# LayerNorms of three token tiles taken as two tiles and then one, in a two-block transformer tower

**Trace summary.** How to read it: one execution, slowest core, us unless ns; L and a number is a source line. 1 busy time by engine, 2 the same in 40 slices (tenths; PEclk the granted TensorE clock), 3 DMA queues, 4 the chain that set the end, 5 groups by cost and what they waited for, 6 DMA issues and landing times.

```text
span 307.0 us, 6537 instructions
## 1 busy us (share of the span) xinstructions
PE 280.8 (91%) x2618; PEld 252.0 (82%) x2618; DVE 201.0 (65%) x463; ACT 168.1 (55%) x332; POOL 60.3 (20%) x58
## 2 busy tenths in 40 slices
PE   8799998989999999899999999988789799898991
PEld 5797876869778989899998999777577687888891
DVE  2594728785765685855442884647669789566985
ACT  1385866456787265539663870751355648836420
POOL 0352302210923231100000000203132241010601
PEclk9999999997999999899999999999999999999997
DMA  6990430000000160030230411101100000000001
GB/s 218 353 321 1 112 143 1 2 0 2 2 0 2 23 235 3 2 105 0 79 102 2 152 46 62 58 4 29 29 2 0 2 2 0 3 0 2 0 25 35
DMA packets 6925, 16.59 MB, mean 54 GB/s; under 512 B 1164, under 2 KB 3888, under 8 KB 6896
## 3 DMA queue, kind: packets, MB, share of 16 engines
q1 hardware_dynamic: 5840, 15.05, 14.9%
q10 hardware_dynamic: 1056, 1.13, 1.3%
HBM read 15.29 MB, written 0.88 MB: 53 GB/s over the span
## 4 chain that ended last, share of the span: by engine, by line
PE 70%; DVE 11%; ACT 7%; issue 5%; DMA 3%; POOL 2%; ACTq 1%; POOLq 0%; DVEq 0%
PE R L530 6%; PE R L531 6%; PE R L532 6%; PE G L537 6%; PE G L623 5%; PE R L650 4%; PE G L541 4%; PE G L538 4%; PE G L539 4%; PE G L540 4%; PE R L684 4%; DMA cols_sb<-in_cols 3%; ACT hid_tmp L985 3%; POOL rs L1484 2%; PE G L634 2%
## 5 line engine op out<-in xcount | busy, mean ns | idle before, releaser
L985 ACT ACTIVATE hid_tmp<-G,hcols_sb 128x288 f32<-128x288 f32 x84 | 37.1, 493 | 44.5 <-PE G L541 37.9
L530 PE MATMUL R<-w_parts,hid_hi 128*96 128x192 f32 x216 | 54.9, 254 | 0.7 <-DVE hid_lo L1251 0.7
L531 PE MATMUL R<-w_parts,hid_hi 128*96 128x192 f32 x216 | 54.6, 253 | 0.0
L532 PE MATMUL R<-w_parts,hid_lo 128*96 128x192 f32 x216 | 54.4, 252 | 0.0
L1484 POOL TENSOR_TENSOR rs<-shifted_var,mhalf 96x3 f32<-96x3 f32 (+3 forms) x13 | 14.1, 1084 | 156.0 <-DVE shifted_var L1113 155.8
L1251 DVE TENSOR_TENSOR hid_lo<-hid_tmp,hid_hi 128x576 fp32r<-128x576 f32 x33 | 25.0, 768 | 24.5 <-ACT hid_hi L997 24.4
L530 PEld LDWEIGHTS R<-w_parts,hid_hi 128*96 128x96 f32 x216 | 35.1, 162 | 1.4 <-issue 1.3
L531 PEld LDWEIGHTS R<-w_parts,hid_hi 128*96 128x96 f32 x216 | 35.1, 163 | 0.0
L532 PEld LDWEIGHTS R<-w_parts,hid_lo 128*96 128x96 f32 x216 | 35.1, 162 | 0.0
L537 PE MATMUL G<-XT_hi,w_parts 128*128 128x288 f32 x72 | 23.2, 323 | 1.6 <-DVE XT_hi L1182 1.2
L997 ACT ACTIVATE hid_hi<-hid_tmp 128x576 fp32r<-128x576 f32 x33 | 22.6, 685 | 1.1
(11 more groups left out here) (179 smaller groups left out, 701.3 us busy)
## 6 DMA issues: line engine op xcount, KB each, us to landing
raw_w<-in_ew SPq DMA_DIRECT2D x4, 768.0 KB, 4.3
raw_w<-in_ew SPq DMA_DIRECT2D x4, 576.0 KB, 3.7
keys<-in_x SPq DMA_DIRECT2D x3, 288.0 KB, 5.3
keys<-in_x SPq DMA_DIRECT2D x1, 864.0 KB, 10.5
raw_w<-in_mw SPq DMA_DIRECT2D x1, 768.0 KB, 15.1
raw_w<-in_fw SPq DMA_DIRECT2D x1, 768.0 KB, 4.3
brows_sb<-in_brows SPq DMA_DIRECT2D x1, 675.5 KB, 12.6
values<-in_conv_w ACTq DMA_DIRECT2D x2, 288.0 KB, 4.5
```

Source lines behind the costliest of these rows:

```text
L530: mm(o, w[0], m[0], start=start, stop=False)
L531: mm(o, w[0], m[1], start=False, stop=False)
L532: return mm(o, w[1], m[0], start=False, stop=stop)
L985: out_of(turn, A(tmp[:, u, :], gbanks(turn, 128, BLOCK)[:, u, :], ACT.Gelu, bias=hcols_sb[:, bias, 2 * i + u:2 * i + u + 1]))
```

**Starting point.**

| quantity | value |
|---|---|
| median of three executions | 310.36 us (309.74 to 315.93) |
| the profiled execution | 309.03 us, span 307.0 us |
| mean granted TensorE clock | 0.981 of full speed |
| TensorE busy | 280.8 us, 91% |
| VectorE busy | 201.0 us, 65% |
| ScalarE busy | 168.1 us, 55% |
| GpSimd busy | 60.3 us, 20% |
| chain that ended last | TensorE 70%, VectorE 11%, ScalarE 7%, issue 5%, DMA 3%, GpSimd 2% |

**Reference program.**

```python
h = tok(x)                                     # patches, position table
h = _layernorm(h + attn0(h))                   # 12 heads, (1 + A + A*A/2) normalised
y = h + softmax_attn(ln1(h))                   # first half of L0_ffn
y = y + mlp(y)                                 # hidden 768, exact gelu
y = y + sum_e comb[e] * expert_e(ln2(y))       # 4 experts, top 2
h = _layernorm(h + y)
h = _layernorm(h + single_head_attn(h))        # one head of 192
x1 = h + attn(n1(h))                           # two halves of the batch, own gains
h = _layernorm(h + x1 + mlp(n2(x1)))           # three widths summed for the second half
```

**Modification.** The projection `p` of a block signals after its second tile (`projected`) and after its third. VectorE adds the residual to the first two tiles, takes their statistics and hands their variance over; the third tile follows in `st`. GpSimd takes two powers, one for two tiles and one for the third. `n` normalises two tiles after the first power and one after the second. For "ln2" and "b", whose first two tiles already had their statistics early, mean, variance and power now follow them at once. The last norm ("d", second block) was in two parts before. The transposes of `x 2` start on two tiles. The four engine lists and `IDLE` are new: `IDLE` had 41 matmuls in 18 places and has 66 in 26.

```diff
 IDLE = {
-    ("k", 0, 0): 6, ("W", 0, 1, 2): 4, ("q", 1, 0): 2, ("W", 1, 0, 0): 1, ("T", 1, 0, 2): 1, ("x", 2, 1): 4,
-    ("x", 3, 0): 4, ("h", "E0", 0, 0): 3, ("x", 3, 1): 1, ("t2", 0): 1, ("s2", 1): 2, ("W", 3, 0, 1): 1,
-    ("T", 3, 0, 2): 2, ("v", 3, 1, 0): 1, ("T", 3, 1, 2): 2, ("h", "F", 0, 0): 1, ("x", 6, 1): 1,
-    ("h", "V1", 1, 0): 4,
+    ("k", 0, 0): 5, ("T", 0, 1, 2): 4, ("x", 1, 1): 6, ("h", "M", 0, 0): 1, ("x", 2, 1): 3, ("h", "M", 1, 0): 2,
+    ("x", 3, 0): 6, ("gate", 0): 1, ("x", 3, 1): 4, ("s", "E0", 0): 1, ("h", "E0", 1, 2): 3, ("s2", 0): 2,
+    ("z2", 0): 2, ("s2", 1): 5, ("q", 3, 0): 1, ("t2", 1): 1, ("vt", 3, 0): 3, ("W", 3, 0, 1): 5, ("h", "F", 0, 0): 3,
+    ("O", 3, 1): 2, ("p", 3, 1): 3, ("h", "F", 1, 0): 1, ("h", "F", 1, 2): 2, ("h", "V1", 1, 0): 3,
+    ("h", "V1", 1, 1): 1, ("s", "V1", 1): 1,
 }
...
 def project_out(a, b):
...
-                last.then_inc(full, 1)
+                    if t > 0:
+                        last.then_inc(projected if t == 1 else full, 1)
...
             def statistics(norm, b):
-                ts = range(b * BTILES, (b + 1) * BTILES)
+                t = b * BTILES + 2
                 if norm in NORM_OF.values():
-                    a = {n: a for a, n in NORM_OF.items()}[norm]
-                    wait_emptied(dve, ("p", a, b))
-                    row_statistics(Y, ts)
+                    turn = ("p", {n: a for a, n in NORM_OF.items()}[norm], b)
+                    wait_full(dve, turn)
+                    out_of(turn, v.tensor_tensor(Y[:, t, :], gslots(turn, TILE, BTILES)[:, 2, :], RB[:, t, :], ALU.add))
+                    wait_emptied(dve, turn)
+                    row_statistics(Y, [t])
...
-                deviations(norm, ts[2:] if (norm, b) == LAST_NORM else ts)
+                deviations(norm, [t])
...
-                ts = range(b * BTILES, (b + 1) * BTILES)
-                if (norm, b) == LAST_NORM:
-                    dve.wait_ge(rstd, NORM_NO[norm, b] + 2)
-                    ts = ts[2:]
-                else:
-                    dve.wait_ge(rstd, NORM_NO[norm, b] + 1)
-                normalise_tiles(dst, src, i, ts)
+                first = b * BTILES
+                if (norm, b) != LAST_NORM:
+                    if not residual:
+                        dve.wait_ge(rstd, RSTD_NO[norm, b] + 1)
+                    normalise_tiles(dst, src, i, range(first, first + 2))
+                if not residual:
+                    dve.wait_ge(rstd, RSTD_NO[norm, b] + 2)
+                normalise_tiles(dst, src, i, [first + 2])
...
             def add_projection(a, b):
                 turn = ("p", a, b)
-                wait_full(dve, turn)
+                g = gslots(turn, TILE, BTILES)
+                first = b * BTILES
                 wait_resid(f"A{a}", b)
-                out_of(turn, v.tensor_tensor(Y[:, bt(b), :], gslots(turn, TILE, BTILES), RB[:, bt(b), :], ALU.add))
+                dve.wait_ge(projected, PROJ_NO[turn] + 1)
+                ins = v.tensor_tensor(Y[:, first:first + 2, :], g[:, 0:2, :], RB[:, first:first + 2, :], ALU.add)
...
+                row_statistics(Y, range(first, first + 2))
+                dve.wait_ge(dve_step, steps[0])
+                deviations(NORM_OF[a], range(first, first + 2))
...
             def inverse_deviation(norm, b):
                 n = NORMS[norm]
-                parts = [(0, BTILES)] if (norm, b) != LAST_NORM else [(0, 2), (2, BTILES)]
-                for i, (lo, hi) in enumerate(parts):
+                for ready, no, lo, hi in ((pair_stats, PAIR_NO, 0, 2), (third_stats, THIRD_NO, 2, BTILES)):
                     at = slice(b * BTILES + lo, b * BTILES + hi)
-                    pool.wait_ge(stats, NORM_NO[norm, b] + 1 + i)
+                    pool.wait_ge(ready, no[norm, b] + 1)
                     g.tensor_tensor(rs[:, 0:n, at], shifted_var[:, 0:n, at], mhalf[:, 0:n, lo:hi], ALU.pow).then_inc(rstd, 1)
```

More of the change, by code:

```diff
@@ L230 @@
 LAST_NORM = ("d", 1)
-NORM_NO, NORMED_FIRST, NORMED = {}, {}, {}
+NORMED_FIRST, NORMED = {}, {}
 _at = 0
@@ L236, with _norm @@
     if _p[0] == "n":
-        NORM_NO[_p[1:]] = len(NORM_NO)
         NORMED_FIRST[_p[1:]] = _at
+def _norm(piece):
+    if piece[0] == "p" and piece[1] in NORM_OF:
+        return (NORM_OF[piece[1]], piece[2])
+    if piece[0] == "s" and piece[1:] in NORM_BEHIND:
+        return (NORM_BEHIND[piece[1:]], piece[2])
+    return None
+PAIR_NO = {n: i for i, n in enumerate([_norm(p) for p in VECTOR_ORDER if _norm(p)])}
+THIRD_NO = {n: i for i, n in enumerate([p[1:] for p in VECTOR_ORDER if p[0] == "st"])}
+RSTD_NO = {n: 2 * i for i, n in enumerate([_norm(p) for p in POOL_ORDER if _norm(p)])}
+PROJ_NO = {p: i for i, p in enumerate([p for p in ORDER if p[0] == "p"])}
+PLAIN_NO = {p: i for i, p in enumerate([p for p in VECTOR_ORDER if p[0] == "p" and p[1] == 1])}
 WIDTH = {"V1": KEEP[1], "V2": KEEP[2]}
@@ L394, in tower @@
         o_ready = sem("o_ready")
-        stats = sem("stats_ready")
+        pair_stats = sem("pair_statistics_ready")
+        third_stats = sem("third_tile_statistics_ready")
+        projected = sem("projected_tiles")
+        summed = sem("summed_tiles")
         rstd = sem("rstd_ready")
@@ L573, in tokens_to_channels @@
                     wait_emptied(pe, ("c", b))
-                elif k == 2:
-                    wait_emptied(pe, ("p", 1, b))
                 g = gbanks(turn, 128, BLOCK)
                 for t in range(BTILES):
+                    if k == 2 and t == 0:
+                        pe.wait_ge(summed, PLAIN_NO["p", 1, b] + 1)
+                    elif k == 2 and t == 2:
+                        wait_emptied(pe, ("p", 1, b))
                     if k not in (0, 2):
@@ L1112, in deviations @@
                     link(v.tensor_scalar(shifted_var[:, 1, at], var, 1.0 + EPS, EPS * EPS, ALU.mult, ALU.add))
-                v.tensor_scalar(shifted_var[:, 0, at], var, EPS, None, ALU.add).then_inc(stats, 1)
+                v.tensor_scalar(shifted_var[:, 0, at], var, EPS, None, ALU.add).then_inc(
+                    pair_stats if len(ts) == 2 else third_stats, 1)
             def statistics(norm, b):
-                ts = range(b * BTILES, (b + 1) * BTILES)
+                t = b * BTILES + 2
                 if norm in NORM_OF.values():
-                    a = {n: a for a, n in NORM_OF.items()}[norm]
-                    wait_emptied(dve, ("p", a, b))
-                    row_statistics(Y, ts)
+                    turn = ("p", {n: a for a, n in NORM_OF.items()}[norm], b)
[3 more added lines that the diff above has]
+                    row_statistics(Y, [t])
                 else:
@@ L1125, in statistics @@
                     dve.wait_ge(rfree, BTILES * (SECOND_NO["s", *rnd] + 1))
-                    row_statistics(RB if norm == "b" else Y, ts[2:])
+                    row_statistics(RB if norm == "b" else Y, [t])
                 dve.wait_ge(dve_step, steps[0])
-                deviations(norm, ts[2:] if (norm, b) == LAST_NORM else ts)
+                deviations(norm, [t])
             def normalise_tiles(dst, src, i, ts):
@@ L1230, in add_projection @@
                 turn = ("p", a, b)
-                wait_full(dve, turn)
+                g = gslots(turn, TILE, BTILES)
+                first = b * BTILES
                 wait_resid(f"A{a}", b)
-                out_of(turn, v.tensor_tensor(Y[:, bt(b), :], gslots(turn, TILE, BTILES), RB[:, bt(b), :], ALU.add))
+                dve.wait_ge(projected, PROJ_NO[turn] + 1)
+                ins = v.tensor_tensor(Y[:, first:first + 2, :], g[:, 0:2, :], RB[:, first:first + 2, :], ALU.add)
+                if a == 1:
+                    ins.then_inc(summed, 1)
+                else:
+                    link(ins)
+                if a == 1:
+                    wait_full(dve, turn)
+                    out_of(turn, v.tensor_tensor(Y[:, first + 2, :], g[:, 2, :], RB[:, first + 2, :], ALU.add))
+                    return
+                row_statistics(Y, range(first, first + 2))
+                dve.wait_ge(dve_step, steps[0])
+                deviations(NORM_OF[a], range(first, first + 2))
             def hidden_lower(rnd, b, i):
@@ L1269, in second_sum @@
                         row_statistics(RB if norm == "b" else Y, range(t - 2, t))
+                        dve.wait_ge(dve_step, steps[0])
+                        deviations(norm, range(t - 2, t))
                         if (norm, b) == LAST_NORM:
-                            dve.wait_ge(dve_step, steps[0])
-                            deviations(norm, range(t - 2, t))
-                            dve.wait_ge(rstd, NORM_NO[norm, b] + 1)
+                            dve.wait_ge(rstd, RSTD_NO[norm, b] + 1)
                             normalise_tiles(H, Y, 0, range(t - 2, t))
```

**Predicted.** The prediction took TensorE, busy 280.8 of 307.0 us, to bound the kernel. 5 us recoverable against 1.5 us charged for fillers made about 3.5 us less: 306.8 us, range 301.5 to 312.0.

**Outcome.** The edit saved 1.4% of the run time.

The kernel after takes 305.38 us (median of four executions, 304.86 to 305.88) against 310.05 us: a ratio of 0.9859, 95% interval 0.9827 to 0.9892. The profiled execution took 304.86 us, its span is 302.8 us.

The account below looks back on a forecast made before the run.

Parts of the forecast that it names:

- The power for the first two tiles comes about 1.5 us earlier: Norm behind a projection: first two tiles start 0.66 us earlier, their sum, statistics and power about a third shorter; 1.5 us together.
- The chains from projection to transposes shorten by about 8 us in all: Four norms at 1.1 us, 0.9 for each half of n2, 0.4 for ln2 and b: about 8 us shorter.
- 5 us are recoverable from the gaps, with the idle matmuls (fillers) that stood in them: TensorE's gaps: of the 8 us shorter chains 5 us count, since TensorE works on other pieces meanwhile.
- 25 more fillers cost 1.5 us net: TensorE: 25 added idle matmuls take 5 to 8 us, mostly in gaps idle anyway; 1.5 us charged.
- GpSimd has room for 11 more powers: GpSimd, 20% busy, was claimed to have room for the 11 added powers; no time charged.
- The way to the other side, fillers ahead of ready work and engines made late (314.5 us): Fillers and new lists delay TensorE: 6 us added, 2 recovered, about 314.5 us; chance 0.10 for slower by over 2%.

**Why the prediction was right in its number and wrong in its account.**

The change made the kernel 1.4% faster (310.05 us before, or 309.74 us without one execution of 315.93 us, and 305.38 us after), and 306.8 us with a range of 301.5 to 312.0 us had been forecast. The main cause has two halves of about equal size, 2 to 2.5 us each. The first is TensorE's clock, which the added idle matmuls keep up: the kernel before with just twelve more of them took 307.2 to 308.0 us where the clock stood at 0.992 to 0.993, and the kernel before beside it 309.2 to 310.9 us at 0.981 to 0.987. The second half, down to 305.4 us at the same clock, is the rest of the change (the kernel after was timed apart from the other runs): the norms in two parts, the lists made for them and the places of the idle matmuls in these lists. The parts are needed for it: the new lists and idle matmuls with norms of three tiles took 311.9 us at a clock of 0.993, 6.5 us more than the kernel after; VectorE waited 11.0 us for GpSimd's powers there, 2.8 us in the kernel after. Whether the new lists are needed as much is not shown: the two parts in the old lists with the twelve idle matmuls took 309.1 to 310.3 us, but at a clock of 0.980 to 0.983, where the kernel before takes 308.9 to 310.1 us. At 0.993 that would be 306 to 307.5 us, an estimate from 0.27 us for each 0.001 of clock, at which the kernel with twelve more idle matmuls gained between 0.987 and 0.992.

**The power for the first two tiles comes about 1.5 us earlier.** Right: for the second half of norm "a" it ended 4.58 instead of 6.09 us after the projection's start.

**The chains from projection to transposes shorten by about 8 us in all.** Too much where it can be read: over the six norms behind a projection the way to the transposes fell by 5.1 us, where 4 x 1.1 + 2 x 0.9 = 6.2 had been forecast. In one of the six VectorE's new list put 1.2 us of other work ahead of the normalisation and 0.2 us were left.

**5 us are recoverable from the gaps, with the idle matmuls (fillers) that stood in them.** This is the step that failed. Between 15 us and the end of TensorE's work idle time fell by 7.2 us (16.5 to 9.3), but fillers grew by 8.7 us (12.0 to 20.7); together they are 1.5 us more than before. The time fell because the rest of TensorE's work took less of it, 251.4 instead of 257.1 us, of which 3.4 us are two stretches at half clock that are gone.

**25 more fillers cost 1.5 us net.** Wrong in the count and in the sign. The new list has 71, so 30 were added. Without any behind the first projection, the kernel after took 308.1 to 311.2 us, at clocks of 0.963 to 0.975. It was 0.7 us ahead at 123 us, then met a stretch at half clock at 122 to 127 us and was 1.0 us behind at 191 us; one stretch cost 1.7 us. So fillers do have a price, as the prediction supposed: at the same 0.27 us for each 0.001, the kernel without them would take about 303 us at 0.993, some 2 us less than the kernel after. What the prediction left out is the clock that they return, some 5 us by this estimate. Their places count as much as their number: with the 41 of before in their old places the kernel after took 309.2 and 309.9 us at a clock of 0.987, more than the 308.1 us without them at 0.974. The page of the kernel before had hinted at the clock: its clock line has a 7 and an 8 in its 40 slices, its mean was 0.981, and yet no term of the sum was about it. The Trainium skill, in "TensorE: Matmul & The Clock Gate", section "What's actually happening", puts it as "the default state is throttled, and activity releases the throttle"; the trace agrees as far as the first stretch of the kernel before goes, which began at 70 us behind a wait of 1.34 us.

**GpSimd has room for 11 more powers.** Right: 24 instead of 13, 65.1 instead of 60.3 us busy, and no wait of TensorE's names it.

**The way to the other side, fillers ahead of ready work and engines made late (314.5 us).** It did not come. New lists with whole norms (311.9 us) were late with waits on normalised tiles, 5.0 us of them. The nearest thing to it was the 41 fillers of before in the new lists: the last transpose for the second half of "ln2" started at 124.65 us with them and at 122.73 us without any, before the clock had fallen once in either.

So the number came out only 1.4 us high by luck, since two errors had opposite signs: recovered idle time was counted that became filler, and the clock was not counted.

**What to carry to other kernels.**

On a saturated TensorE, look for slices of the page in which the clock line dips and price each as the time lost at half clock, before counting idle time as the gain: here two of them were 3.4 of 307 us. Judge an idle matmul by a run without it and read the mean clock beside the time, since it has a price in time and a return in clock, and its place in the list decides which is larger. A list of pieces tuned to one grain of dependence belongs to that grain: here the new lists with norms of three tiles were 6.5 us slower than with two parts, at the same clock.

**What was unexpected.**

The clock can fall with no idle time in the records: with two gaps of the kernel before filled, TensorE was busy for 12.00 of 12 us from 116 to 128 us and then worked at half clock for most of 4 us, beginning about 1 us behind the two gate products (24 matmuls with 4 columns each). This was one execution, at a mean clock of 0.963; five others of the same kernel stood at 0.992 to 0.993, where the trace of the new lists with whole norms (0.993) shows no such stretch. So the order of instructions does not decide it alone, and what else does was not found.

GpSimd's power on 96 rows has a large fixed part: on average 1457 ns for six elements a row and 1002 for three in the kernel before, 1033 for four, 803 for two and 593 for one in the kernel after. Splitting one call of six into four and two costs it 1.04 + 0.69 = 1.73 us against 1.36 us in the second half of norm "a", and the first result is still 0.3 us sooner.
